# Degree inverses in the PSUM bank, mask casts on ScalarE, and the third layer's y and pair terms as split f16 products

### What is the reference?

```
h = relu(ln(x)); x += hypergraph_conv(relu -> ln -> hypergraph_conv)(h, adj)     # layer 1
    # H = adj != 0, w = adj[0];  Dn = H @ w;  Dn = where(Dn > 0, 1 / Dn, 0)
h = relu(ln(x)); x += attention(h, nodemask, adj)                               # layer 2, 8 heads of 64
h = relu(ln(x))                                                                 # layer 3
    y = h @ w;  s = y @ a
    A = s[:, None] + s[None, :];  A = tanh(A / 8) * 8;  A = where(A >= 0, A, 0.1 * A)
    A = exp(A) * adj;  A = A / sum(A) * sum(adj);  x += A @ h @ w
h = relu(ln(x)); x += relu([h, adj @ h / deg] @ W.T)                            # layer 4
```

### Which lines change?

The mask casts move from VectorE to ScalarE, straight from the bytes and without the two intermediate copies, and the weight row's high part goes there too; its low part moves to GpSimd. The degree's sum, floor and masked inverse are held in free columns of the PSUM bank that the product was written to. In layer 3, h2 is transposed first and cut into f16 parts (ScalarE high, VectorE low); y is a split product with one more column, which holds w @ a, so that column 256 of y is s. The row term is a split product with w @ a repeated over 128 columns, and the tanh takes its scale. Two weight groups are added to the preparation at the start. The order strings of all engines but SP are new.

```diff
     "B": ("B", tiles("wo", NT, "lnb2_stats") + [("lnb2",), ("h2",), ("sj",), ("sb",)]
-          + tiles("leaky", NT) + tiles("h2t", FD) + tiles("y", NT) + tiles("pair_exp", NT)
+    "B": ("B", tiles("wo", NT, "lnb2_stats") + [("lnb2",), ("h2",)]
+          + tiles("h2t", FD) + tiles("y", NT) + [("sb",)] + tiles("leaky", NT) + tiles("pair_exp", NT)
...
+            def mask(b):                                   # GpSimd
+                pool.wait_ge(wcol_done, b.nth(2, 1))
+                pool.tensor_tensor(wcol2[:, :, 1], wcol[:], wcol2[:, :, 0], ALU.subtract).then_inc(wcol_done, 1)
...
+            def mask(b):                                   # ScalarE
+                act.wait_ge(mask_in, b.nth(32, 32))
...
+                act.activation(mbias[:, b.slot], mrow8[:], ACT.Identity, bias=unmask[:], scale=MASKED).then_inc(mask_done, 1)
+                act.activation(escale[:, b.slot], mcol8[:], ACT.Copy, scale=DIM_HEAD ** -0.5).then_inc(mask_done, 1)
+                act.activation(zscale[:, b.slot], mcol8[:], ACT.Copy, scale=wmix[:, 0:1]).then_inc(mask_done, 1)
...
+                act.activation(gmask[:, b.index % 3], mcol8[:], ACT.Copy, scale=wmix[:, 1:2]).then_inc(mask_done, 1)
...
+                act.activation(wcol2[:, :, 0], wcol[:], ACT.Copy).then_inc(wcol_done, 1)
...
             def sb_(b):                                    # ScalarE
                 act.wait_ge(ready["sb"], b.nth(1, 1))
+                act.wait_ge(by_dve["y"], b.nth(4, 4))
...
-                                   bias=sj8[:, j:j + 1], scale=1.0 / TANH_RANGE).then_inc(by_act["sb"], 1)
+                                   bias=sj8[:, j:j + 1], scale=wback[:, 6:7]).then_inc(by_act["sb"], 1)
...
-                act.activation(hbt[:, f, :], bank_of(b, "h2t", f), ACT.Copy).then_inc(by_act["h2t"], 1)
+                act.activation(cols3[:, 0, f, :], bank_of(b, "h2t", f), ACT.Copy, scale=COL_SCALE)\
+                    .then_inc(by_act["h2t"], 1)
...
             def mask(b):                                   # VectorE
-                dve.tensor_copy(mrow[:], mrow8[:]).then_inc(mask_done, 1)
-                dve.tensor_copy(mcol[:], mcol8[:]).then_inc(mask_done, 1)
-                dve.wait_ge(mask_done, b.nth(6, 2))
-                dve.tensor_scalar(mbias[:, b.slot], mrow[:], 1.0, MASKED, ALU.subtract, ALU.mult).then_inc(mask_done, 1)
-                dve.tensor_scalar(escale[:, b.slot], mcol[:], DIM_HEAD ** -0.5, None, ALU.mult).then_inc(mask_done, 1)
...
             def dn(b):                                     # VectorE
+                work = bank_of(b, "dn")
+                total, floor, kept = [work[:, 64 + n * NT:64 + (n + 1) * NT] for n in range(3)]
                 dve.wait_ge(ready["dn"], b.nth(1, 1))
-                dve.reduce_sum(dsum[:], bank_of(b, "dn")[:, 0:2 * NT].rearrange("p (t c) -> p t c", c=2), AX_X)\
-                    .then_inc(by_dve["dn"], 1)
-                dve.tensor_scalar(dpos[:], dsum[:], 0.0, None, ALU.is_gt).then_inc(dn_step, 1)
-                dve.tensor_scalar(dinv[:], dsum[:], TINY, None, ALU.max).then_inc(dn_step, 1)
-                dve.reciprocal(dinv[:], dinv[:]).then_inc(dn_step, 1)
-                dve.tensor_tensor(dinv[:], dinv[:], dpos[:], ALU.mult).then_inc(dn_step, 1)
-                dve.tensor_scalar(dinv1[:], dinv[:], wback[:, 0:1], None, ALU.mult).then_inc(dn_step, 1)
+                dve.reduce_sum(total, work[:, 0:2 * NT].rearrange("p (t c) -> p t c", c=2), AX_X).then_inc(dn_step, 1)
+                dve.tensor_scalar(floor, total, TINY, None, ALU.max).then_inc(dn_step, 1)
+                dve.reciprocal(dinv[:], floor).then_inc(dn_step, 1)
+                dve.scalar_tensor_tensor(kept, total, 0.0, dinv[:], ALU.is_gt, ALU.mult).then_inc(dn_step, 1)
+                dve.tensor_scalar(dinv[:], kept, 1.0, None, ALU.mult)
+                dve.tensor_scalar(dinv1[:], kept, wback[:, 0:1], None, ALU.mult).then_inc(by_dve["dn"], 1)
...
-            def h2(b):                                     # VectorE, the pair terms
-                    dve.tensor_tensor_reduce(th[:, 1 + t // 2, t % 2 * D:(t % 2 + 1) * D], hb[:, t, :], warow[:],
-                                             1.0, 0.0, ALU.mult, ALU.add, sj[:, t:t + 1]).then_inc(sj_done, 1)
-                    dve.tensor_scalar(th[:, 0, t * P:(t + 1) * P], ident[:], sj[:, t:t + 1], None, ALU.mult)\
-                        .then_inc(diag_done, 1)
+            def y(b, t):                                   # VectorE
+                dve.tensor_scalar(sj8[:, t:t + 1], bank_of(b, "y", t)[:, D:D + 1], wback[:, 6:7], None, ALU.mult)\
+                    .then_inc(by_dve["y"], 1)
...
+                ("B", "h2t"): low_columns("h2t", cols3, COL_SCALE),
...
             def sb_(b):                                    # TensorE
-                pe.matmul(out_, ones[:], th[:, 0, :], start=True, stop=True).then_inc(ready["sb"], 1)
+                split_product(out_, lambda part, f: wrep[:, part, f, :], lambda part, f: cols3[:, part, f, :])\
+                    .then_inc(ready["sb"], 1)
...
             def y(b, t):                                   # TensorE
-                for f in range(FD):
-                    last = pe.matmul(out_[:, 0:D], hbt[:, f, t * P:(t + 1) * P], wl2[:, f, :],
-                                     start=(f == 0), stop=(f == FD - 1))
+                split_product(out_[:, 0:D + 1], lambda part, f: cols3[:, part, f, t * P:(t + 1) * P],
+                              lambda part, f: wy[:, part, f, 0:D + 1])\
```

More of the change, by code:

```diff
@@ L110 @@
         "sp": ("JJJJXXTTTTTTTTTTTTTTTTOOBOO"),
[L111 to L117, removed]
+        "pool": ("KKKKGFFBBBBFBBFOOFOO"),
+        "act": ("VVVEEVHQJJEQJEJHEEEGQFHFFEFHFEEQQHQEEZZHZEFEFHFFBEEZFFBHBEEEHBFBBFBEBEBBFBHFEEBEHFHF"
+                "FFFEEHFEEHFBFFBEBFEFFHFBEEHBBBFOOFFOFFO"),
+        "dve": ("VMMVIMMVIMVMQLIMQMKLKKIFKFQBFLMBMFMBBIMBBBIBLBMQMQQLMIFLFFMFFFFIFNMLMMFFIBMBILFFBMBF"
+                "MBBLIMMFBBIBBFFFFFLNBBLBBBBMMIMMBLMIBBFLMLFFFIBMMBNFIFFFLFFFFFFFFLFBNBBFBFBBBBFF"),
+        "pe": ("VVSSVVSQSJJQJKJKKKQBFSSFFFPBFBBQQSSQPPZZZFFPFFSSZFFBSBPFFBBBBBSFPFPSSPBBBBPFFFPFSFFF"
+                "FSBPBFPFFPFBFFFFBBBPPBPBFBFBFF"),
     },
@@ L209, in gnn_kernel @@
         w3s = sb("w3s", [P, 2, FD, 2 * D], F16)
-        wmax = sb("wmax", [P, 5, 2])
-        wpow = sb("wpow", [P, 5])
-        wscale = sb("wscale", [P, 5])
+        wmax = sb("wmax", [P, 7, 2])
+        wpow = sb("wpow", [P, 7])
+        wscale = sb("wscale", [P, 7])
         wmix = sb("wmix", [P, 2])
-        wback = sb("wback", [P, 5])
+        wback = sb("wback", [P, 7])
         w2t = sb("w2t", [P, HD, D])
@@ L217, in gnn_kernel @@
         wvo = sb("wvo", [P, 2, FD, D], F16)
-        wl2 = sb("wl2", [P, FD, D])
+        wy = sb("wy", [P, 2, FD, D + 2], F16)
+        wrep = sb("wrep", [P, 2, FD, P], F16)
         b1row = sb("b1row", [P, DH])
@@ L316, in gnn_kernel @@
         by_dve = {n: sem(f"{n}_dve") for n in ("dn", "m", "u", "h1t", "h3t", "w1", "z", "m2", "x1", "qk", "v", "max",
-                                              "heads", "gz", "wo", "o2", "agg")}
+                                              "heads", "gz", "y", "h2t", "wo", "o2", "agg")}
         mask_done = sem("mask_done")
@@ L357, in gnn_kernel @@
                  "x1": (by_dve, 4), "h1t": (by_dve, 2), "qk": (by_dve, 8), "v": (by_dve, 4), "zv": (by_act, 4),
-                 "gz": (by_dve, 4), "wo": (by_dve, 4), "at": (by_act, 8), "sb": (by_act, 4), "h2t": (by_act, 2),
-                 "y": (by_act, 4), "o2": (by_dve, 4), "h3t": (by_dve, 2), "zp": (by_act, 4),
+                 "gz": (by_dve, 4), "wo": (by_dve, 4), "at": (by_act, 8), "sb": (by_act, 4), "h2t": (by_dve, 2),
+                 "y": (by_dve, 4), "o2": (by_dve, 4), "h3t": (by_dve, 2), "zp": (by_act, 4),
                  "agg": (by_dve, 4)}
@@ L557, in pair_exp @@
                 pool.tensor_tensor(th[:, t, :], th[:, t, :], adjb[:, t, :], ALU.mult).then_inc(pair_done, 1)
-            walk("pool", {("F", "ln0"): ln_scales("ln0", 0), ("F", "h0"): h0, ("B", "gexp"): gexp, ("A", "orow"): olow,
+            walk("pool", {("F", "ln0"): ln_scales("ln0", 0), ("F", "mask"): mask, ("F", "h0"): h0, ("B", "gexp"): gexp, ("A", "orow"): olow,
                              ("F", "ln1"): ln_scales("ln1", 0), ("F", "ln2"): ln_scales("ln2", 0),
@@ L581, in _ @@
             for high, full, group in ((w1s[:, 0], w1full, 0), (wqks[:, 0], qkfull, 1), (wvs[:, 0], vfull, 1),
-                                      (w3s[:, 0], w3full, 2), (wo[:, 0], wofull, 3), (wvo[:, 0], wvofull, 4)):
-                act.wait_ge(s_wscale, 13)
+                                      (w3s[:, 0], w3full, 2), (wo[:, 0], wofull, 3), (wvo[:, 0], wvofull, 4),
+                                      (wy[:, 0, :, 0:D], wfull, 5), (wy[:, 0, :, D:D + 1], wacol[:].unsqueeze(2), 6)):
+                act.wait_ge(s_wscale, 15)
                 act.activation(high, full, ACT.Copy, scale=wscale[:, group:group + 1]).then_inc(s_whigh, 1)
```

(94 more changed lines are left out.)

61 lines of the change are left out of this document (25 added, 36 removed).

### Where does the old version spend its time?

One profiled execution on the slowest core, in us unless ns is written; L12 is line 12 of the kernel. 1 busy time (PEld: TensorE's weight loads), 2 busy tenths in 40 slices (PEclk: granted clock), 3 DMA queues, 4 the chain that ended last, 5 costly groups with the idle time before them and its releaser, 6 DMA issues.

```text
span 2145.7 us, 46301 instructions
## 1 busy us (share of the span) xinstructions
PE 1892.5 (88%) x16350; PEld 1306.3 (61%) x16350; DVE 1715.1 (80%) x4086; ACT 1518.6 (71%) x2967; POOL 581.9 (27%) x588
## 2 busy tenths in 40 slices
PE   3478899998999999898999999899999989999866
PEld 2245566675766667575666667576666757666544
DVE  2467797979879797988979797997979798896832
ACT  1448686876968687787868687696868778786732
POOL 0111232324133232324223132413322231422121
PEclk8689999999999999999999999999999999999987
DMA  4024535445454544545463544545454454544430
GB/s 116 1 66 95 125 80 124 91 85 127 93 129 84 130 85 91 118 94 125 85 134 77 120 94 87 125 97 130 81 126 87 92 122 95 121 89 99 104 84 10
DMA packets 671987, 210.05 MB, mean 98 GB/s; under 512 B 634640, under 2 KB 654736, under 8 KB 671760
## 3 DMA queue, kind: packets, MB, share of 16 engines
q1 hardware_dynamic: 671760, 207.09, 44.9%
HBM read 47.62 MB, written 8.39 MB: 26 GB/s over the span
## 4 chain that ended last, share of the span: by engine, by line
PE 48%; DVE 21%; ACT 12%; issue 12%; POOL 4%; SPq 1%; DMA 1%; DVEq 0%; ACTq 0%; POOLq 0%
PE bank L1133 11%; PE psO L1270 6%; PE bank L1189 5%; PE bank L1333 5%; ACT rows L683 4%; DVE rows L952 4%; PE psS L1252 3%; PE bank L1167 3%; PE bank L1207 3%; PE bank L1217 2%; ACT rbuf L622 2%; DVE deg L1003 2%; PE bank L1182 2%; DVE stats L859 2%; ACT th L743 1%
## 5 line engine op out<-in xcount | busy, mean ns | idle before, releaser
L683 ACT ACTIVATE rows<-rows,nbias,escale 128x512 f32<-128x512 f32 x512 | 412.4, 808 | 80.3 <-DVE nbias L959 79.9
L952 DVE CUSTOM_DVE_ANT_0 rows<-psS,mbias 128x512 f32<-128x512 f32 x512 | 338.9, 681 | 7.4 <-PE psS L1252 4.4
L966 DVE TENSOR_TENSOR pieces<-rows,pieces 128x1024 f16<-128x1024 f32 x256 | 323.0, 1262 | 18.1 <-ACT pieces L696 17.2
L696 ACT ACTIVATE pieces<-rows 128x1024 f16<-128x1024 f32 x256 | 269.4, 1053 | 1.3
L1270 PEld LDWEIGHTS psO<-vs,pt 128*128 128x128 f16 x6144 | 218.8, 100 | 43.2 <-issue 20.5
L513 POOL TENSOR_TENSOR vpe<-moments,eps_tile 128x4 f32<-128x4 f32 x80 | 44.1, 551 | 726.2 <-DVE moments L868 726.2
L1252 PE MATMUL psS<-qk 64*128 64x512 f16 x1536 | 206.2, 381 | 37.8 <-DVE smax L952 36.1
L1270 PE MATMUL psO<-vs,pt 128*128 128x64 f16 x6144 | 226.5, 197 | 7.5 <-DVE orow L979 4.8
L1133 PE MATMUL bank<-cols,wqks 128*128 128x512 f16 x768 | 186.4, 387 | 16.5 <-DVE vs L930 12.0
L557 POOL TENSOR_TENSOR th<-th,adjb 128x512 f32<-128x512 f32 x64 | 87.6, 1388 | 389.9 <-ACT th L743 389.9
L540 POOL TENSOR_TENSOR th<-th,adjb 128x512 f32<-128x512 f32 x64 | 101.0, 1597 | 180.7 <-ACT th L713 180.7
(11 more groups left out here) (183 smaller groups left out, 4260.9 us busy)
## 6 DMA issues: line engine op xcount, KB each, us to landing
rbuf<-in_adj_dram SPq DMA_DIRECT2D x16, 1024.0 KB, 6.3
adjb<-in_adj_dram SPq DMA_DIRECT2D x64, 256.0 KB, 3.5
xs<-in_x_dram SPq DMA_DIRECT2D x16, 512.0 KB, 8.4
pt<-pieces SPq DMA_TRANSPOSE x512, 2.8
out_dram<-hb SPq DMA_DIRECT2D x16, 512.0 KB, 3.1
th<-in_L_gnn_W_dram SPq DMA_DIRECT2D x2, 512.0 KB, 5.3
adjb<-in_L_gnn_W_qkv_dram SPq DMA_DIRECT2D x4, 256.0 KB, 6.1
mrow<-in_nodemask_dram SPq DMA_DIRECT2D x16, 64.0 KB, 8.4
```

The lines of the kernel that those rows point to most:

```text
L683: act.activation(rows[:, slot, e, :], rows[:, slot, e, :], ACT.Exp, bias=nbias[:, slot, e:e + 1], scale=escale[:, b.slot, t:t + 1], accum_ ...
L696: act.activation(pieces[:, n % PIECE_SLOTS, 0], rows[:, n % ROW_SLOTS], ACT.Copy).then_inc(high_done, 1)
L952: dve.tensor_tensor_reduce(rows[:, slot, e, :], psS[2 * (k % 2) + e][:], mbias[:, b.slot], 1.0, -3.4e38, ALU.add, ALU.max, smax[:, slot, e ...
L966: dve.tensor_tensor(pieces[:, n % PIECE_SLOTS, 1], rows[:, n % ROW_SLOTS], pieces[:, n % PIECE_SLOTS, 0], ALU.subtract).then_inc(low_done, 1)
```

### How fast was the old version?

| what | us |
|---|---|
| time, median of 3 runs (2143.05 to 2146.47) | 2145.03 |
| the profiled execution's own time; its span | 2147.39; 2145.7 |
| PE busy over the span | 1892.5 (88%) |
| DVE busy | 1715.1 (80%) |
| ACT busy | 1518.6 (71%) |
| POOL busy | 581.9 (27%) |
| from 800 to 1060 us: PE, DVE, ACT busy | 244.78, 226.95, 200.21 |
| DVE, casts of mask (L840 to L846) and of the weight row (L851, L853) | 69.6 and 20.5 |
| DVE, degree inverse (L874 to L884) | 91.3 |
| DVE, pair terms (L1016 to L1021) | 45.5 |

### What happened to the run time?

The kernel now needs 2.3% less time.

The changed kernel takes 2097.43 us (2096.18 to 2100.51, 4 runs) where the kernel before takes 2145.75 us in the same comparison: a ratio of 0.9773, with a 95% interval of 0.975 to 0.9796. That is 48.3 us less; 2079 us were forecast, in a range of 2045 to 2115 us.

What follows compares the result with a forecast made beforehand. TensorE was taken as the engine closest to full, held up by VectorE. About 60 us from two waits plus 11 from products, less about 5 of costs, is 66 us saved: 2079 us, range 2045 to 2115.

Steps and rivals of the forecast that it cites:

- two waits of TensorE: TensorE's waits for VectorE's q/k evacuation (56.0 us) and row maxima (36.1 us): about 60 of their 92 us come back.
- most of a 2 us step is waiting: VectorE's 128x4 mask cast (1907 ns) and inverse steps (1766, 2120 ns) are mostly waiting or overhead; their like take 160 ns.
- The step that failed: Longer weight preparation and the longer way from h2 to the tanh in the last batch cost about 5 us.
- The named danger: Tanh needs transposes, evacuations and y first; exponentials 5 us late a batch would give about 2160 us; slower chance 0.07.
- The products of layer 3: Full-precision products of 60.0 and 17.7 us go, split products of about 45 and 22 us come: TensorE 11 us less.
- VectorE's 175 us: Casts (90 us), inverse (91 to perhaps 20), row product, scaling and diagonals (45) go: about 175 less of VectorE's 1715 us.

### Why the time fell by 48 us, and not by 98

The main cause of the gain is the degree inverse and the mask casts, which VectorE no longer does in the way of TensorE. With these two alone, layer 3 and order as before, the kernel took 2047.3 us instead of 2145.4, 98.1 us less. The inverse alone gained 52.7 us and the casts alone 36.1 us. The rest of the change, the split layer 3 with the new order strings, gave 50.1 us of that back, which leaves the 2097.4 us measured.

The prediction of 2079 us added 60 us from two waits of TensorE and 11 us from its products, and took off 5 us for the rest. That it came within 18 us is in good part luck: the gain from the waits was put 38 us too low, and the rest, which was to give another 6 us on balance, took 50 us away, so most of the two errors cancels.

**That most of a 2 us step is waiting: right.** The prediction read this from means of 1766 to 2120 ns beside 160 ns for like steps. The steps of the old inverse that were long had all their operands in SBUF and each ended when a piece of GpSimd's work, of 2.3 to 2.6 us, ended. With the six new steps on values in SBUF, in the old order, the kernel took 2197.1 us; with the values in the PSUM bank 2092.7 us, and each step 0.16 to 0.21 us while GpSimd worked. Part of those 104 us is the PSUM bank, which the new steps hold to their end: TensorE waited 80.4 us for the last of them. The Trainium skill, "SBUF — State Buffer", section "Who interferes with whom", has the rule: casts and scalar steps in a two-port mode, and steps with two SBUF inputs, contend with GpSimd for a port pair, and whichever issues second "fully blocks (not throttle)". The trace agrees that the block is full: the held steps ended within 0.03 us of GpSimd's pieces. Which came second it doesn't show: the last step's record begins up to 0.02 us before that of the piece that holds it.

**That the two waits of TensorE are worth about 60 of 92 us: too low for the mechanism.** In the old order their removal was worth 98.1 us, more than the 92.1 us of waiting. From the profile of the kernel before to that of this kernel, TensorE's idle time fell by 78.5 us (253.2 to 174.7), and with the same products its busy time fell by another 23.2 us (1892.5 to 1869.3), which the prediction left out. The granted clock accounts for that part: after a wait of 3.9 us for the q/k evacuation it stood at 0.66 for 1.9 us and at 0.57 for 2.5 us, so mostly at the lower of its two levels (1.2 instead of 2.4 GHz). That costs another 1.7 us or so in a batch, an estimated 24 us in 14 batches; with both waits gone the granted clock is 1.00 from 300 to 1900 us. The products of the folded v weights that ran in that stretch went from 65.0 to 49.9 us of busy time. With the inverse alone changed they cost 50.1 us, but TensorE's whole busy time fell by 0.8 us only: a wait of up to 2.3 us for the row maxima was left in each batch, the granted clock after one of them was 0.56 for 3.5 us, and the v products rose from 91.0 to 101.0 us. The Trainium skill, "TensorE: Matmul & The Clock Gate", section "What's actually happening", describes this as a gate that passes half of the clock's pulses when the engine has been idle. The trace agrees: 0.57 and 0.66, means of a stretch, lie between half and full.

**The step that failed: what the rest costs.** The prediction gave 5 us for the longer weight preparation and for the longer way to the tanh in the last batch, and nothing for the new order strings in the batches between. The two items that it named were about right: the first product on a batch's data began at 65.5 us instead of 62.0, and in the last batch the way from the layer norm's last step on GpSimd to the first pair term there took some 16 us before and after. What came instead is spread over all batches: TensorE's idle time is 236.4 us in the changed kernel and 174.7 us with the inverse and the casts alone, 61.7 us more, while its busy time is 10.3 us less. Of these 61.7 us, 45.7 lie between 300 and 1900 us, where a batch takes 118.4 to 118.9 us instead of 115.8. Four waits grew from 11.5 us together with the inverse and the casts alone (8.9, 2.6, and none for the other two) to 90.6 us: for the last layer norm's rows (29.8), the pair exponentials (23.7), the q/k evacuations (20.2) and the evacuations of m (16.9); some smaller waits of the old order went.

**The named danger came true in part, and the split products are not what brings it.** The prediction's way to a slower kernel was the longer path to the tanh, with the exponentials late by 5 us a batch. The path is longer: from the first step of h2 to the first tanh it took 14.0 us in a steady batch and 5.8 before. But the first pair term, which needs the exponentials, began 18.3 us after that step of h2 and 16.6 before, 1.7 us later. With layer 3 put back to its old form inside the new strings, the four waits stayed at 30.1, 20.3, 20.6 and 16.6 us, 87.6 us together. So they go with the new order strings and not with the split products. The way to the tanh was still 12.5 us there; a short one inside the new strings was not tried. That kernel took 2136.4 us; it has waits of 23.5 and 16.1 us that neither the changed kernel nor the one with the inverse and the casts alone has, because the strings weren't made for its layer 3, so its time is no price for the strings alone. Which letters of the strings make the waits, and whether the split layer 3 can run in strings as tight as the old ones, was not tried; its products themselves are cheaper.

**The products of layer 3: right in kind, a little large.** 11 us less were forecast; the two products went from 77.7 to 70.8 us. A product of 257 columns cost 47.5 / 384, or 124 ns, where the estimate had 116.

**VectorE's 175 us: wrong by 100, and it cost nothing that was seen.** Busy time fell by 74.3 us. Much of the waiting for GpSimd moved to other steps with SBUF operands: the low parts of the probabilities rose from 323.0 to 359.9 us, the scaled maxima from 56.5 to 71.9 us, the pair terms' denominators from 11.1 to 25.3 us. The long ones among the maxima and the denominators, 15 of each, end within 0.04 us of a piece of GpSimd's; the 37 long low parts end 1.1 us after one, about the time that such a step takes alone (1.19 us at the shortest). Busy time that is waiting for another engine can't be booked as work saved.

**Where the values lie stopped mattering in the new order.** In the changed kernel, SBUF values for the inverse gave 2100.9 us against 2097.4: the new strings put the inverse between two pieces of GpSimd's work. So in the kernel as changed the order alone keeps the six steps short, and in the old order PSUM did.

### What carries over to other kernels?

When a tiny VectorE step takes ten times what its like takes, look at what GpSimd does at that moment: if both end together, move the operands to PSUM, the work to ScalarE, or the step to a gap, and price it by the wait behind it, with the lower clock that follows. Change one thing at a time in a scheduled kernel: here two small edits in the old order gained 98 us, and the same edits with a new order and a new layer 3 gained 48. Compare idle time of the bounding engine, and not the busy time of the engine that was relieved.

### What did the runs show of the hardware that was not expected?

VectorE's busy time contains its waiting for GpSimd: a step of 128x4 values showed 2.39 us as busy. GpSimd's time stretches as well: its add of 128x1024 values to x rose from a mean of 2356 ns before to 3218 ns after. In 14 of 16 batches it now begins while a low part of VectorE's is running and takes 3.34 to 3.35 us; in one of them it began at 1583.75 us, VectorE's step ended at 1584.88, and it ended at 1587.10. And a wait of 3.9 us was followed by a granted clock of 0.57, while between 300 and 1900 us of the changed kernel, where TensorE is never idle for more than 1.4 us on end, the granted clock is 1.00.
